# A fused sequence layer on 8 cores: q transposed by a DMA within SBUF, 1-lambda folded into Wc, rhs quantized by column blocks, loads and the last two tiles in another order

**Trace summary.** The page is one execution under the profiler, slowest core; times in us unless marked ns, Lnnn a source line. Parts: engine busy times, 40 slices in busy tenths (PEclk is TensorE's granted clock), DMA queues, the critical chain, the costliest instruction groups (busy, mean ns, idle before and its releaser), DMA issues.

```text
span 1718.4 us, 30342 instructions; the slowest of 8 cores (1716.1 to 1718.5 us)
## 1 busy us (share of the span) xinstructions
PE 1611.4 (94%) x10800; PEld 1040.9 (61%) x10800; DVE 1099.2 (64%) x1658; ACT 798.3 (46%) x1292; POOL 655.3 (38%) x266
## 2 busy tenths in 40 slices
PE   5881999999999999999999999999999999999984
PEld 4560666666666666666666666666666666666631
DVE  5147776667666766676667666666766676667553
ACT  4120554544454454455445544454545445445444
POOL 2520543444344434443443344344434443444230
PEclk9895999999999999999999999999999999999997
DMA  8424222111211121212121211211121112120100
GB/s 241 139 62 126 95 74 75 64 60 62 75 52 72 63 74 50 75 62 75 50 74 63 74 50 67 70 62 62 62 74 52 73 62 74 50 85 27 51 25 37
DMA packets 35093, 122.02 MB, mean 71 GB/s; under 512 B 6656, under 2 KB 6656, under 8 KB 33920
## 3 DMA queue, kind: packets, MB, share of 16 engines
q1 hardware_dynamic: 34944, 120.09, 20.4%
HBM read 86.52 MB, written 33.56 MB: 70 GB/s over the span
## 4 chain that ended last, share of the span: by engine, by line
PE 89%; DVE 4%; DMA 3%; ACT 2%; issue 2%; SPq 1%; POOL 0%; DVEq 0%; ACTq 0%; POOLq 0%
PE psa L286 38%; PE psb L322 36%; PE psc L346 13%; PE psq L335 2%; DMA csrow<-small 1%; PE psb L302 1%; DVE pool L502 1%; DMA pool<-rhsT 0%; DMA pool<-wbT 0%; DMA XT<-xT 0%; DVE pool L504 0%; DVE pool L534 0%; DMA csr<-csrow 0%; DVE pool L420 0%; ACT pool L599 0%
## 5 line engine op out<-in xcount | busy, mean ns | idle before, releaser
L250 POOL TENSOR_TENSOR hl<-gS,hh 128x1024 bf16<-128x1024 f32 x64 | 136.1, 2127 | 461.5 <-ACT hh L568 461.5
L222 POOL TENSOR_TENSOR xl<-XT,xh 128x1024 bf16<-128x1024 f32 x64 | 143.8, 2246 | 428.8 <-ACT xh L553 428.8
L346 PE MATMUL psc<-qrs,qT 128*128 128x512 bf16 x1024 | 237.7, 386 | 57.3 <-DVE qrs L506 41.4
L286 PE MATMUL psa<-xh,wbh 128*128 128x256 bf16 x2048 | 249.2, 276 | 22.5 <-ACT xh L553 22.5
L399 DVE SCALAR_TENSOR_TENSOR pool<-psb,pool 128x512 f32<-128x512 f32 x128 | 88.1, 690 | 269.4 <-PE psb L322 269.3
L286 PE MATMUL psa<-xh,wbl 128*128 128x256 bf16 x2048 | 247.1, 274 | 3.2 <-DVE wbl L377 3.2
L286 PE MATMUL psa<-xl,wbh 128*128 128x256 bf16 x2048 | 246.3, 274 | 3.3 <-POOL xl L222 3.3
L322 PE MATMUL psb<-wcl,hh 128*128 128x512 bf16 x1024 | 241.9, 379 | 0.0
L322 PE MATMUL psb<-wch,hh 128*128 128x512 bf16 x1024 | 241.9, 379 | 0.0
L322 PE MATMUL psb<-wch,hl 128*128 128x512 bf16 x1024 | 241.9, 379 | 0.0
L239 POOL TENSOR_TENSOR pool<-pool,bcr 128x1024 f32<-128x1024 f32 x64 | 209.4, 3272 | 77.1 <-DMA pool<-x 56.5
(11 more groups left out here) (72 smaller groups left out, 1520.6 us busy)
## 6 DMA issues: line engine op xcount, KB each, us to landing
XT<-xT SPq DMA_DIRECT2D x64, 512.0 KB, 3.9
pool<-x SPq DMA_DIRECT2D x64, 512.0 KB, 4.7
y<-pool SPq DMA_DIRECT2D x64, 512.0 KB, 2.6
pool<-wbT SPq DMA_DIRECT2D x4, 1024.0 KB, 10.2
pool<-wcT SPq DMA_DIRECT2D x4, 1024.0 KB, 7.6
pool<-rhsT SPq DMA_DIRECT2D x8, 512.0 KB, 6.8
pool<-rhs SPq DMA_DIRECT2D x8, 512.0 KB, 5.4
pool<-lraw SPq DMA_DIRECT2D x1, 512.0 KB, 6.0
```

Of the source, the lines that this page charges most:

```text
L222: e.tensor_tensor(xl[c & 1][:, h * 1024:(h + 1) * 1024], XT[m % 2][:], xh[c & 1][:, h * 1024:(h + 1) * 1024], OP.subtract).then_inc(g_xl, 1)
L250: e.tensor_tensor(hl[c & 1][:, h * 1024:(h + 1) * 1024], gS[:, h * 1024:(h + 1) * 1024], hh[c & 1][:, h * 1024:(h + 1) * 1024], OP.subtrac ...
L286: ins = e.matmul(ps1[b][:, jo * CT:(jo + 1) * CT], wt[:, kk * D + j * 128: kk * D + (j + 1) * 128], xt[p][:, kk * CT:(kk + 1) * CT], start ...
L346: ins = e.matmul(ps3[h][:], qT[i % 2][:, kk * 128:(kk + 1) * 128], qrs[:, kk * D + h * 512: kk * D + (h + 1) * 512], start=(kk == 0), stop ...
```

**Starting point.**

| What | Value |
| --- | --- |
| time, median of 3 runs | 1721.68 us (1719.63 to 1724.22) |
| the profiled execution's own time | 1720.18 us |
| its span on the slowest core (core 1) | 1718.5 us; the eight cores 1716.1 to 1718.5 us |
| TensorE busy | 1611.4 us, 94% |
| VectorE, ScalarE, GpSimd busy | 1099.2, 798.3, 655.3 us (64%, 46%, 38%) |
| TensorE's share of the chain that ended last | 89% |
| DMA traffic | 122.02 MB, mean 71 GB/s |

**Reference program.**

```
lam = sigmoid(log_lambda_raw)
x_b = einsum('btd,ed->bte', x, Wb) + bb
values = (1.0 - lam) * x_b
h_all = linear_recurrence(lam, values)          # h[t] = lam * h[t-1] + values[t]
z = einsum('btd,ed->bte', h_all, Wc) + bc + x
z = layernorm(z) * gamma + beta
x1 = layernorm(x + z)                           # the first layer's output, added to x
s_l = max(|x1|, per row) / 127
s_r = max(|rhs|, per column) / 127
acc = int8(round(x1 / s_l)) @ int8(round(rhs / s_r))
y = layernorm(x1 + acc * s_l * s_r)
```

**Change tried.** The recurrence runs on the unscaled `x_b`, and 1-lambda is multiplied into the rows of Wc when they are split (`wc_hi`, `wc_lo`); bb is divided by it for that. rhs is loaded once, as columns: each block of 128 columns gets its maximum (`rhs_max`), is scaled, rounded and clipped (`rhs_A`, `rhs_clip`, `rhs_round`), transposed on TensorE (`rhs_T`) and copied to `qrs` (`rhs_evac`), spread over steps 0 to 2; the row of scales is made by TensorE transposes (`scale_row`) and no longer goes through DRAM. The loads are issued in another order, and the first quarter of Wb comes in halves. `tq` and `q_T` are gone: SyncE issues a DMA that transposes the quantized tile from SBUF to SBUF (`turn_q`). After the last `mm1` step, TensorE runs the last two `mm2` first and then four `mm3`.

```diff
...
+                def load_wc(n):
+
+                    e.wait_ge(v_wl, n + 1)
+                    e.dma_start(ST[n].rearrange("p (k f) -> p k f", k=2),
+                                bass.AP(wcTd, n * 256 * D, [[D, 128], [128 * D, 2], [1, D]])).then_inc(ld_wc[n], 16)
+
+                def load_r(j):
+                    if j == 7:
+                        e.wait_ge(v_rr, 1)
+                    elif j:
+                        e.wait_ge(v_cl, (4, 4, 6, 6, 8, 8)[j - 1])
+                    e.dma_start(RS[j], bass.AP(rhsTd, j * 128 * D, [[D, 128], [1, D]])).then_inc(ld_r[j], 16)
+
+                def turn_q(i):
+
+                    if i >= 2:
+                        e.wait_ge(p_m3, 2 * (i - 2) + 2)
+                    else:
+
+                        e.wait_ge(p_rt, 7 + i)
+                    e.wait_ge(v_q, i + 1)
+                    e.dma_start_transpose(qT[i % 2][:].rearrange("p (k f) -> p k f", k=NDT),
+                                          qb[i % 2][:]).then_inc(ld_qT[i % 2], 16)
+
                 load_xT(0)
-                e.dma_start(lamc, lrd.ap().rearrange("(t p) -> p t", p=128),
-                            allow_slow_non_contiguous=True).then_inc(ld_lam, 16)
-                e.dma_start(bbc, bbd.ap().rearrange("(t p) -> p t", p=128),
-                            allow_slow_non_contiguous=True).then_inc(ld_bb, 16)
+                e.dma_start(ST[0][:, 0:1024], wbTd.ap()[0, :, 0:1024]).then_inc(ld_wb[0], 16)
+                e.dma_start(ST[0][:, 1024:2048], wbTd.ap()[0, :, 1024:2048]).then_inc(ld_wb[4], 16)
                 load_xT(1)
-                load_w(wbTd, 1)
-                load_w(wbTd, 2)
-                load_w(wbTd, 3)
+                for n in range(1, 4):
+                    e.dma_start(ST[n], wbTd.ap()[n]).then_inc(ld_wb[n], 16)
                 load_xT(2)
+                load_xT(3)
                 for n in range(4):
...
+                    load_wc(n)
+                load_r(0)
                 e.dma_start(bcr[:], bass.AP(bcd, 0, [[0, 128], [1, D]])).then_inc(ld_bc, 16)
                 load_x(0)
+                for j in range(1, 4):
+                    load_r(j)
+                e.dma_start(bet[:], bass.AP(bed, 0, [[0, 128], [1, D]])).then_inc(ld_be, 16)
+                e.dma_start(gam[:], bass.AP(gad, 0, [[0, 128], [1, D]])).then_inc(ld_g, 16)
                 load_x(1)
...
+                load_xT(4)
+                for j in range(4, 8):
+                    load_r(j)
+                load_xT(5)
...
                 for s in range(NT + 3):
                     if s + 6 < NH:
                         load_xT(s + 6)
                     if 4 <= s + 2 < NT:
                         load_x(s + 2)
+                    if 0 < s < NT - 2:
+                        turn_q(s - 1)
+                    if s == NT - 2:
+                        turn_q(NT - 3)
+                        turn_q(NT - 2)
+                        turn_q(NT - 1)
...
+                def rhs_clip(j):
+
+                    e.wait_ge(a_rA, j + 1)
+                    e.tensor_scalar(RS[j], RS[j], cxc, 127.0, OP.subtract, OP.min).then_inc(g_rc, 1)
...
                 x_lo(0)
                 x_lo(1)
                 for s in range(-2, NT):
-                    if s < 0:
-                        wc_lo(2 * s + 4)
-                        wc_lo(2 * s + 5)
...
+                        for t, (bt, wt) in enumerate(((qT[0], wch), (qT[1], wch), (qT[0], wcl))):
                             for kk in range(NDT):
-                                ins = e.matmul(ps2[h][:], bt[:, kk * 128:(kk + 1) * 128],
+                                if h == 0 and t == 0:
+                                    e.wait_ge(a_ch, kk + 1)
+                                if h == 0 and t == 2:
+                                    e.wait_ge(v_cl, kk + 1)
+                                ins = e.matmul(ps3[h][:], bt[:, kk * 128:(kk + 1) * 128],
                                                wt[:, kk * D + h * 512: kk * D + (h + 1) * 512],
                                                start=(idx == 0), stop=(idx == 23))
                                 idx += 1
                         ins.then_inc(p_bc, 1)
...
+                def rhs_T(j):
+
+                    e.wait_ge(v_rr, j + 1)
+                    if j:
+                        e.wait_ge(a_rt, j)
+                    else:
+                        e.wait_ge(v_id, 2)
+                    for kk in range(NDT):
+                        ins = e.transpose(psq[:, kk * 128:(kk + 1) * 128],
+                                          qT[j % 2][:, kk * 128:(kk + 1) * 128], idb[:])
+                    ins.then_inc(p_rt, 1)
...
+                def scale_row():
+
+                    e.wait_ge(v_cs, 16)
+                    e.wait_ge(v_bc, 2)
+                    for j in range(NDT):
+                        ins = e.transpose(ps3[j // 4][:, (j % 4) * 128:(j % 4 + 1) * 128],
+                                          csc[:, j:j + 1].broadcast_to([128, 128]), idf[:])
+                    ins.then_inc(p_cs, 1)
...
-                for s in range(-2, NT + 2):
-                    if 0 <= s - 2:
-                        tq(s - 2)
-                    if s + 2 < NT:
-                        c, h = (s + 2) // 2, s % 2
-                        mm1(c, 2 * h)
-                        mm1(c, 2 * h + 1)
+                for s in range(-2, NT - 2):
+                    c, h = (s + 2) // 2, s % 2
+                    mm1(c, 2 * h)
+                    if s == 1:
+                        rhs_T(2)
+                    if s == 2:
+                        rhs_T(6)
+                    mm1(c, 2 * h + 1)
+                    if s == 1:
+                        rhs_T(3)
+                    if s == 2:
+                        rhs_T(7)
+                        scale_row()
                     if 0 <= s - 2:
                         mm3(s - 2, 0)
                         mm3(s - 2, 1)
                     if s == 0:
                         bias_row()
-                    if 0 <= s < NT:
+                    if 0 <= s:
                         mm2(s, 0)
+                        if s < 2:
+                            rhs_T(4 * s)
                         mm2(s, 1)
+                        if s < 2:
+                            rhs_T(4 * s + 1)
...
+                for i in range(NT - 2, NT):
+                    mm2(i, 0)
+                    mm2(i, 1)
+                for i in range(NT - 4, NT):
+                    mm3(i, 0)
+                    mm3(i, 1)
...
+                def wc_lo(k):
+
+                    e.wait_ge(a_ch, k + 1)
+                    e.scalar_tensor_tensor(wrow(wcl, k), strow(k), omc[:, k:k + 1], wrow(wch, k),
+                                           OP.mult, OP.subtract).then_inc(v_cl, 1)
+
+                def rhs_max(j):
+                    e.wait_ge(ld_r[j], 16)
+                    e.tensor_reduce(csc[:, j:j + 1], RS[j], AX.X, OP.max,
+                                    apply_absolute_value=True).then_inc(v_mx, 1)
+                    e.wait_ge(v_mx, j + 1)
+                    e.tensor_scalar(csc[:, j:j + 1], csc[:, j:j + 1], 1e-12, i127, OP.max, OP.mult).then_inc(v_cs, 1)
+                    e.wait_ge(v_cs, 2 * j + 1)
+                    e.reciprocal(ics[:, j:j + 1], csc[:, j:j + 1]).then_inc(v_cs, 1)
+
+                def rhs_round(j):
+                    e.wait_ge(g_rc, j + 1)
+                    if j < 2:
+
+                        e.wait_ge(p_bc, 2)
+                    else:
+                        e.wait_ge(p_rt, j - 1)
+                    e.tensor_scalar(qT[j % 2][:], RS[j], -127.0, None, OP.max).then_inc(v_rr, 1)

...
-                def rhs_quant(j):
-                    n = 8 + j
-                    e.wait_ge(ld_r[n % 4], 16 * (n // 4 + 1))
-                    e.tensor_tensor(RS[n % 4], RS[n % 4], icsr, OP.mult).then_inc(v_rq, 1)
-                    e.wait_ge(v_rq, 2 * j + 1)
-                    e.tensor_scalar(RS[n % 4], RS[n % 4], cxc, cxc, OP.add, OP.subtract).then_inc(v_rq, 1)
-                    e.wait_ge(v_rq, 2 * j + 2)
-                    e.tensor_scalar(qrs[:, j * D:(j + 1) * D], RS[n % 4], 127.0, -127.0,
-                                    OP.min, OP.max).then_inc(v_rr, 1)
...
+                z_evac(NT - 2, 1)
+                norm1_t(NT - 2)
+                norm1_r(NT - 2)
+                z_evac(NT - 1, 0)
+                absmax(NT - 2)
+                z_evac(NT - 1, 1)
+                norm1_t(NT - 1)
+                q_round(NT - 2)
+                norm1_r(NT - 1)
+                mm3_evac(NT - 4)
+                absmax(NT - 1)
+                q_round(NT - 1)
+                mm3_evac(NT - 3)
+                mm3_evac(NT - 2)
+                mm3_evac(NT - 1)
...
+                def wc_hi(k):
+                    e.wait_ge(ld_wc[k // 2], 16)
+                    if k == 0:
+                        e.wait_ge(v_om, 1)
+                    e.activation(wrow(wch, k), strow(k), AF.Copy, scale=omc[:, k:k + 1]).then_inc(a_ch, 1)
+
```

(275 more changed lines are left out.)

67 lines of the change are left out of this document (15 added, 52 removed).

**Effect.** New time over old: 0.9621, so faster.

The changed kernel takes 1656.03 us (median of 4 runs, 1654.15 to 1658.04), the kernel before beside it 1720.66 us (1719.52 to 1724.22): a ratio of 0.9621, 95% interval 0.9602 to 0.9641, or 64.6 us less.

The account below looks back on a forecast made before the run. TensorE was taken to bound the steady steps at 24.74 us each. Savings of 26 us in the steps, 55 us in the front and 17 us in the tail, together 98 us, gave 1624 us (1604 to 1650).

Parts of the forecast that it names:

- q turned by a DMA: Steady steps: some 58 steps each lose 0.45 us of q's transposition on TensorE, 26 us together; the replacing DMA is hidden.
- The way to a slower time that was named: Steady steps: transposing DMA takes about 27 us, 22 us are free; 62 steps wait, about 1934 us; slower given 0.09.
- The front: Before step 3: that step starts near 130 us instead of 185.5 us, 55 us less.
- The first matmul: Start of the front: 13 us added until TensorE's first matmul.
- Weights still loading: In the front: about 8 us added for weights not yet loaded.
- VectorE late with rhs: Steps 0 to 2 in the front: 8 us added because VectorE delivers rhs late.
- TensorE's own work: Before step 3: about 97 us of TensorE work plus some 5 us of added transposes, 102 us.
- The tail: From the end of the last full step to the kernel's end: 57 us instead of 74 us, 17 us less.

**Why the prediction was right in its mechanism and wrong in its time.**

The main cause of the measured outcome is this: on a core that keeps its clock the kernel is 91 us shorter than before (core 0 with 1627.6 us beside 1718.5 us of the slowest core before), but some 26 us of that are lost again on one pair of cores in every run. That pair's TensorE was granted a clock of 0.81 from about 100 to 260 us, after a stop of 8.7 to 9.8 us on all cores, in which TensorE waits for VectorE to round a block of rhs. With that stop filled by matmuls whose results are not used, no pair fell and the kernel took 1628.2 and 1629.6 us, beside 1655.7 us of the changed kernel on the same chip. The forecast was 1624 us (1604 to 1650); 1656.0 us was measured.

- **q turned by a DMA: right.** It was forecast that each of 58 steps loses the 0.45 us of the transposes on TensorE, 26 us, and that the DMA that replaces them is hidden. A step fell from 24.74 to 24.29 us, 25.9 us together. The DMA lands 3.1 us after its issue and has some 18 us more. The Trainium skill, "Advanced Engine Details and Errata", section X-Bar Transpose (TRN2), says that transposing DMAs are as fast as plain ones; the trace agrees roughly in the time from issue to landing, 3.1 us beside 2.7 us for a store of y, though the tile has 256 KB (128 x 1024 x 2 bytes) and the store 512 KB. The way to a slower time that was named, a DMA of 27 us, did not come.
- **The front: right in size on six cores, in part by luck.** 55 us were forecast (step 3 at 130 us); on the six cores that kept their clock step 3 starts at 132 to 138 us, on core 0 at 134.15 us, 51.3 us earlier than on the slowest core before. The terms were further off than their sum. The first matmul, forecast at 13 us, came at 9.2 us on core 0. Weights still loading were to cost another 8 us, and no wait for them shows behind the first matmul; one wait of 2.0 us is for the split of x. VectorE late with rhs was put at 8 us, and TensorE waited 14.4 us for it (11.1 for the rounded blocks, 3.3 for the row of scales). TensorE's own work was put at 102 us, at the durations of full clock; what is left of the 134.15 us is 108.5 us. About half of that difference lies right behind two waits, at a granted clock of 0.50 to 0.63: 3.26 instead of 1.89 us for 8 matmuls of 512 columns behind the stop, 5.29 instead of 3.62 us for 16 behind the last wait.
- **The tail: right, a little large.** 17 us less were forecast (57 us from the last full step, of which only the 21 us of the two `mm2` were worked out); it takes 60.1 us, 13.7 us less than before.
- **The step that failed:** the sum took the steady steps of before, 24.74 us with products of 10.48, 3.45 and 10.36 us at full clock, and took 0.45 us off each; it had no term for the clock behind the wait of some 8 us that it had itself put into the front, and priced that wait by its length alone. On the slowest core these products took 12.60, 4.20 and 12.60 us for four steps from 142.2 us on, 20.5 us; another 8.1 us had built up by then, 3.7 of them because this core ended its stop later. Together that is the 28.6 us by which its last full step ends later than core 0's (1596.08 against 1567.48 us). So the longest wait, 8.7 to 9.8 us, cost some 26 us more, on another stretch and on two cores of eight.

That the fall follows the stop and not the dense early work is shown: with the stop filled there is more such work, and no fall. That it isn't the transposing DMA or the denser steps is shown twice: the first such DMA of the two slow cores is issued at 112 and 114 us, when they had been at 0.81 for over 10 us, and with the front of before plus that DMA and the new end no pair fell (1694.4 us). With the stop lengthened to 34 to 36 us by reductions on VectorE no pair fell either, and the kernel took 1659.9 us, hardly more than the changed kernel with its stop of 9 to 10 us. The kernel before gave no warning: on all its cores TensorE stood still for 41 to 45 us, until about 167 us, and came back to a clock of 1.00. What sets this stop apart stays open. Its length is one candidate; but lengthening it also moves all that follows, and stops of 4.2 to 7.9 us on all cores of the kernel before, which ended between 48 and 58 us, brought no fall.

**What to carry to other kernels.**

Look at the spans and clocks of all cores before reading any chain: here six cores showed the forecast gain and one pair lost more than a quarter of it. A short wait of TensorE that all cores share can cost more than its length, as one of 8.7 to 9.8 us did here, though others of 4.2 to 7.9 us in the kernel before did not; where one is left in a tuned front, look at the granted clock of the 150 us behind it, on every core, before pricing the steps there by rows at full clock. When a chain is spread over four engines in order, as the rhs blocks here, the wait arises where two of them stand behind each other's other work (VectorE behind ScalarE's norm, ScalarE behind VectorE's maximum).

**What the runs showed of the hardware.**

- The granted clock has a value between TensorE's two levels (0.5 is 1.2 GHz, 1.00 is 2.4 GHz): 0.81, at which 48 matmuls of 512 columns took 12.60 us instead of 10.36. It held for about 160 us, with TensorE busy throughout from 130 us on, and then ended, with TensorE as busy as before; it did not come back in the 1,300 us of like steps behind it.
- It came on one pair of neighbouring cores (0 and 1, 2 and 3, 4 and 5, 6 and 7 all occurred), never on two pairs, in 8 of 8 executions of the changed kernel, in two sets of runs. The traces of two of the eight show it by stretch; in the others the spans and mean clocks show the pair (0.970 to 0.974 beside 0.987 to 0.993).
- The Trainium skill, "TensorE: Matmul & The Clock Gate", Part 1, tells of a limiter of the peak current that puts a whole die at 13/16 of the clock once three of its cores run dense matmuls, and holds it while the load lasts. The level agrees with the 0.81 here; the reach and the length don't, since it was a pair and not a die, it ended under load, and all eight cores then ran dense matmuls at 1.00 for 1,300 us. Whether it is that limiter no run here shows.
